# Second cross attention of a gated two-layer block: GpSimd's sum in four parts and later in its queue, VectorE's SBUF-only operations on other steps

## The chip, the cores and the metric

The kernel runs on one NeuronCore of one Trainium2 chip. The metric is the device time of one execution in microseconds. Before the change the median of three runs is 806.95 us (805.17 to 1085.4).

## The reference

Four residual updates of `x` (4 batches of 512 rows, 512 wide) with a context of the same 512 rows, 128 wide. The change touches the third, a causal attention with 16 query heads of width 32 over 4 key heads:

```python
x = x + tanh(g_xattn[0]) * _L0_xattn_ref(_layernorm(x), ctx, ...)
x = x + tanh(g_ffn[0]) * _L0_ffn_ref(_layernorm(x), ...)
x = x + tanh(g_xattn[1]) * _L1_xattn_ref(_layernorm(x), ctx, ctx, ...)
x = x + tanh(g_ffn[1]) * _L1_ffn_ref(_layernorm(x), ...)

def _L1_xattn_ref(q, k, v, q_norm_w, k_norm_w, w_out):
    q, k = _rms_norm(q, q_norm_w), _rms_norm(k, k_norm_w)
    # 16 query heads, 4 key heads; rotary embedding on q and k
    scores = einsum('bgnqd,bgkd->bgnqk', qg, k) / sqrt(32)
    attn = softmax(where(causal, scores, -1e30))
    return concat_heads(einsum('bgnqk,bgkd->bgnqd', attn, v)) @ w_out.T
```

The last update is a gated feed-forward layer whose weights are rounded to -1, 0 or 1 after division by their mean magnitude (`weight_quant`). That rounding of 12 pieces of weights runs beside the attention.

## The kernel before, in words

Each engine has its own program, written out in one loop over steps `u` (`xattn1`); engines meet at semaphores only. There are 16 groups (4 batches of 4 key heads), 11 steps to a group, 44 to a batch. In a step TensorE makes the causal scores of one unit (a 128-row query tile of 1, 2 or 4 heads), and VectorE reduces them to their negated maxima (`maximum`, L1740). There are two banks of scores, so the scores of step `u` wait for the maximum of step `u-2`. After a group's 11 units VectorE splits its maxima into two fp16 parts (`row_parts`, L1748), TensorE turns them to rows and ScalarE copies these four times beside the queries (`rows_out`, L1848). 15 steps behind the scores TensorE makes the same scores again, transposed and less the maximum, and ScalarE takes the exponential (`exponentials`, L1861) from one of three banks.

Behind that TensorE weighs the values (`weigh`), sums the columns (`total`, L2017) and projects a finished batch (`project`, L2033, steps 28 to 31 of the next one). For the column sums GpSimd first adds the weights of the first key tile to those of the second (`summed`, L1665): one add of 128 x 1536 numbers, which waits for the group's eighth exponential and for the column sums of the group before.

While one batch is attended the next is prepared (`prepare`): the keys' squares and scales, row statistics of `x` (L400), and then for each of four 128-row query tiles a chain: VectorE weights it (`weighted`, L420) and multiplies by the cosines (L429); GpSimd multiplies halves by the sines (L439, two) and adds (L445); ScalarE scales and casts (`query_heads`, L451); VectorE makes the third part, the cast's remainder (`query_parts`, L459). TensorE then turns two heads at a time into one bank, `tr`, which ScalarE empties (`turned_out`, L1840); the column sums use that bank too. The rounding of a piece of weights is ScalarE's scaling (L1878), VectorE's clip (L1775) and ScalarE's store (L1882); SP loads the pieces into two slots.

What sets the order is a set of step numbers: `WEIGHT_AT`, `HEADS_AT`, `PARTS_AT` for the query chain, `KEYS_SPLIT` and `STATS` for keys and statistics, `KEYS_OUT` and `HEADS_OUT` for the turns (steps are of the batch before; those before step 0 are done ahead, into banks that are still free), `QUANT_AT` and `QUANT_EVERY` for the weights. Each engine runs its instructions strictly in the order of the steps, and within a step in the order of the code, but an engine is not held to a step's time.

## Time and profile before

| | us |
|---|---|
| median of three runs | 806.95 |
| the profiled execution | 805.56 |
| its span | 803.8 |
| TensorE busy (matmuls) | 654.4 (81%) |
| VectorE busy | 639.3 (80%) |
| ScalarE busy | 616.9 (77%) |
| GpSimd busy | 387.5 (48%) |
| mean granted TensorE clock | 0.917 of full speed |

The stage that is changed runs from about 335 to 642 us of the span. In the section below, a row of stretches gives the stretch from:to and its width, then busy time (and instructions) of PE, PEld, DVE, ACT and POOL, the granted clock of PE, the share of time that DMA was busy, and GB/s. A row of a timeline gives start, duration, engine, line, operation, output<-input, shapes and count, and in brackets the idle time before it and who ended it. A row of a group by form ends with busy time and the mean duration in ns, then the idle time before them. A row of waits gives the total in us, how often, and the longest.

### The profile page before, as it was taken

How to read it: one execution, taken by the hardware profiler on the slowest of the kernel's cores; microseconds unless marked ns; L12 is line 12 of the kernel's file. 1: busy time of each engine (PE TensorE's matmuls, PEld its weight loads, DVE VectorE, ACT ScalarE, POOL GpSimd, SP SyncE). 2: the span in 40 equal slices, each digit the busy share in tenths (PEclk: the TensorE clock that was granted, in tenths of full speed). 3: DMA queues.
4: the chain of work that ended last, by engine and by line, in shares of the span. 5: the costliest groups of instructions: out<-in, count | busy, mean ns of one | idle time of the engine just before them, and what ended most of it. 6: DMA issues, size and time to landing. Idle time of an engine off the chain costs nothing. (4 is left out here: it accounts for less than half of the span.)

```text
span 803.8 us, 13366 instructions
## 1 busy us (share of the span) xinstructions
PE 654.4 (81%) x4982; PEld 353.3 (44%) x4982; DVE 639.3 (80%) x979; ACT 616.9 (77%) x845; POOL 387.5 (48%) x494
## 2 busy tenths in 40 slices
PE   8863276777767776678989988798999979999996
PEld 6431133333324332445555555455555534555553
DVE  3689999999999899898687587856645439999994
ACT  3787699899778898378996588649965626988885
POOL 1116516476597668367266136521211415666652
PEclk9986589799879997868999999899999989999999
DMA  8900220000000000432232012112210000001011
GB/s 308 406 13 0 97 61 2 0 1 1 0 1 0 1 1 1 151 121 73 83 113 87 1 38 73 51 37 77 80 40 2 2 37 0 27 28 40 27 41 52
DMA packets 21904, 43.70 MB, mean 54 GB/s; under 512 B 3920, under 2 KB 8528, under 8 KB 21072
## 3 DMA queue, kind: packets, MB, share of 16 engines
q1 hardware_dynamic: 21840, 42.85, 15.3%
q8 instruction: 40, 0.66, 0.3%
q14 instruction: 24, 0.20, 0.1%
HBM read 38.61 MB, written 4.19 MB: 53 GB/s over the span
## 5 line engine op out<-in xcount | busy, mean ns | idle before, releaser
L1740 DVE TENSOR_REDUCE c_nmax<-c_s 128x1 f32<-128x384 f32 (+3 forms) x176 | 108.3, 633 | 71.2 <-PE c_s L1960 70.9
L1861 ACT ACTIVATE c_probs<-c_e 128x512 f32<-128x512 f32 (+1 forms) x176 | 93.2, 558 | 44.2 <-PE c_e L1990 43.4
L1665 POOL TENSOR_TENSOR c_psum<-c_probs 128x1536 f32<-128x1536 f32 x16 | 56.7, 3542 | 132.1 <-ACT c_probs L1861 132.1
L1418 PE MATMUL b_y<-w2q,b_q2T 128*128 128x512 bf16 x256 | 74.3, 445 | 41.6 <-ACT b_q2T L1318 20.5
L1957 PE MATMUL c_s<-c_kT,c_qaT 96*128 96x128 f16 (+3 forms) x256 | 73.4, 320 | 25.9 <-DVE c_nmax L1740 23.4
L2308 PE MATMUL d_gu<-gateq,d_xqT 128*128 128x512 bf16 (+1 forms) x384 | 83.5, 361 | 0.3
L1389 PE MATMUL b_up<-shared,b_xqT 128*128 128x512 bf16 x256 | 72.8, 411 | 2.5 <-ACT hidden L1284 2.5
L1988 PE MATMUL c_e<-c_qaT,c_kT 104*128 104x512 f16 (+3 forms) x256 | 70.7, 310 | 3.0 <-ACT c_qaT L1848 2.3
L1418 PEld LDWEIGHTS b_y<-w2q,b_q2T 128*128 128x128 bf16 x256 | 26.3, 109 | 80.4 <-issue 35.5
L1957 PEld LDWEIGHTS c_s<-c_kT,c_qaT 96*128 96x128 f16 x256 | 25.5, 101 | 72.4 <-DVE c_nmax L1740 50.3
L1960 PE MATMUL c_s<-c_mask,ident_b 128*128 128x128 bf16 x256 | 52.4, 229 | 0.0
L1990 PE MATMUL c_e<-ident_b,c_mask 128*128 128x128 bf16 x256 | 51.2, 225 | 0.0
L2308 PEld LDWEIGHTS d_gu<-gateq,d_xqT 128*128 128x128 bf16 x384 | 35.2, 97 | 35.9 <-issue 6.0
L439 POOL TENSOR_TENSOR c_xsin<-c_xw,ssin 128x256 f32<-128x256 f32 x32 | 31.7, 1011 | 38.3 <-DVE c_xw L420 38.3
L2243 ACT ACTIVATE d_sg<-d_gu,c_xsin 128x512 f32<-128x512 f32 (+1 forms) x48 | 31.2, 651 | 23.9 <-PE d_gu L2308 23.9
L2331 PE MATMUL d_y<-downq,d_q2T 128*128 128x512 bf16 x176 | 40.6, 379 | 4.0 <-ACT d_q2T L2268 4.0
L1848 ACT ACTIVATE c_qaT<-c_e,c_own 8x512 f16<-8x512 f16 x64 | 38.4, 668 | 4.8 <-PE c_e L1970 4.5
L1389 PEld LDWEIGHTS b_up<-shared,b_xqT 128*128 128x128 bf16 x256 | 26.4, 106 | 35.6 <-issue 13.8
L1094 DVE SCALAR_TENSOR_TENSOR b_h<-b_h,b_rstd,b_ln_b 128x2048 f32<-128x2048 f32 x16 | 38.4, 2398 | 2.3 <-POOL b_rstd L1211 2.2
L2147 DVE SCALAR_TENSOR_TENSOR d_h<-d_gu,c_xsin,d_sg 128x512 f32<-128x512 f32 (+1 forms) x48 | 33.6, 700 | 6.5 <-ACT d_sg L2243 6.3
L1086 DVE SCALAR_TENSOR_TENSOR b_h<-hidden,b_nmu,b_ln_g 128x2048 f32<-128x2048 f32 x16 | 37.6, 2348 | 0.0
L1102 DVE TENSOR_REDUCE b_mx<-b_h 128x1 f32<-128x2048 f32 x16 | 36.5, 2284 | 0.4
(246 smaller groups left out, 1822.2 us busy)
## 6 DMA issues: line engine op xcount, KB each, us to landing
c_stage<-in_gateT SPq DMA_DIRECT2D x16, 704.0 KB, 4.0
c_stage<-in_downT SPq DMA_DIRECT2D x6, 768.0 KB, 4.4
xs<-in_x SPq DMA_DIRECT2D x4, 1024.0 KB, 14.3
a_w1f<-in_w1T SPq DMA_DIRECT2D x2, 2048.0 KB, 16.5
hidden<-in_w2T SPq DMA_DIRECT2D x2, 2048.0 KB, 22.3
out<-xs SPq DMA_DIRECT2D x16, 256.0 KB, 2.0
b_ln_g<-in_ln_g SPq DMA_DIRECT2D x1, 1024.0 KB, 4.8
b_ln_b<-in_ln_b SPq DMA_DIRECT2D x1, 1024.0 KB, 7.0
```

Of the source, the lines that this page charges most:

```text
L1094: nc.vector.scalar_tensor_tensor(out=h2[:, n % H2S, :], in0=h2[:, n % H2S, :], scalar=rstd[:, n:n + 1], in1=ln_b[:], op0=ALU.mult, op1=ALU ...
L1389: nc.tensor.matmul(up_ps[k][:, m * DIM:(m + 1) * DIM], xqT[:, n % 4, c, :], w1q[:, c, at:at + DIM], start=(c == 0), stop=False)
L1418: last = nc.tensor.matmul(y_ps[:], q2T[:, n % 2, c, :], w2q[:, c, :], start=(c == 0), stop=(c == IC - 1))
L1665: nc.gpsimd.tensor_tensor(psum[:], region(slot, 0)[:, :, P:], region(slot, 1), ALU.add).then_inc(psum_ready, 1)
L1740: nc.vector.tensor_reduce(nmax[:, G % 2, i, n:n + heads], s_ps[u % 2][:, 0:heads * (i + 1) * P].rearrange("p (n k) -> p n k", n=heads), ax ...
L1861: nc.scalar.activation(probs[:, G % 2, at:at + width], e_ps[fill % 3][:, 0:width], ACT.Exp).then_inc(e_read, 1)
L1957: nc.tensor.matmul(s_ps[u % 2][:, m * width:(m + 1) * width], qaT[0:AUG, grp * GROUP + n + m, i * P:(i + 1) * P], kT[0:AUG, b % 2, grp, 0: ...
L1960: last = nc.tensor.matmul(s_ps[u % 2][:, m * width + i * P:(m + 1) * width], ident_b[:], mask[:], start=False, stop=True)
L1988: nc.tensor.matmul(e_ps[fill % 3][:, m * width:(m + 1) * width], kT[0:FULL, b % 2, grp, k * P:(k + 1) * P], qaT[0:FULL, h + m, k * P:], st ...
L1990: last = nc.tensor.matmul(e_ps[fill % 3][:, m * width:m * width + P], mask[:], ident_b[:], start=False, stop=True)
L2308: last = nc.tensor.matmul(gu_ps[part % 2][:, half, 0:WIDTHS[k]], xqT[:, n % 2, c, :], gateq[:, c, at:at + WIDTHS[k]], start=(c == 0), stop ...
L2331: last = nc.tensor.matmul(y_ps[:], q2T[:, n % 2, c, :], downq[:, c, :], start=(c == 0), stop=(c == NC1 - 1))
```

## The change

The sum becomes four adds of 128 x 384, one per head of the group, issued four steps later in GpSimd's order; TensorE waits for all four. The clips stand at steps 8 and 2 of a group, their scaling two steps ahead (one before) and their store two behind (three before); the first is at step 96 instead of 87, the last at 156 instead of 164. Weighting, heads, third parts, key split, statistics and head turns get other steps, and one head turn less is done ahead of the stage (its copy on VectorE goes).

```diff
-    SUM_AT, SUM_EVERY, QUANT_AT, QUANT_EVERY = 4, 6, 86, 7
+    SUM_AT, SUM_EVERY = 4, 6
+    CLIP_AT = [96 + PER * (q // 2) + 5 * (q % 2) for q in range(NP)]
+    SUMMED = LAG + 11
...
-    KEYS_OUT, HEADS_OUT = (24, 26), (35, 38, 40, 45, 48, 51, 60, 63)
+    KEYS_OUT, HEADS_OUT = (24, 26), (39, 41, 45, 47, 50, 52, 60, 63)
...
-    early_ps = [bank[:].bitcast(fp16) for bank in (e_ps[0], e_ps[1], e_ps[2], y_ps, av_ps)]
-    EARLY_BY = ("dve", "act", "dve", "act", "dve")
+    early_ps = [bank[:].bitcast(fp16) for bank in (e_ps[0], e_ps[1], e_ps[2], y_ps)]
+    EARLY_BY = ("dve", "act", "dve", "act")
...
-        KEYS, KEYS_SCALED, KEYS_TURNED, KEYS_SPLIT = 3, 6, 8, 18
-        STATS = 9
-        WEIGHT_AT = (16, 20, 26, 28)
-        HEADS_AT, PARTS_AT = (20, 24, 29, 31), (21, 27, 30, 32)
+        KEYS, KEYS_SCALED, KEYS_TURNED, KEYS_SPLIT = 3, 6, 8, 14
+        STATS = 13
+        WEIGHT_AT = (18, 22, 29, 33)
+        HEADS_AT, PARTS_AT = (20, 24, 31, 35), (21, 25, 32, 36)
...
-                nc.gpsimd.tensor_tensor(psum[:], region(slot, 0)[:, :, P:], region(slot, 1), ALU.add).then_inc(psum_ready, 1)
+                for n in range(GROUP):
+                    nc.gpsimd.tensor_tensor(psum[:, n, :], region(slot, 0)[:, n, P:], region(slot, 1)[:, n, :],
+                                            ALU.add).then_inc(psum_ready, 1)
...
-                G, r = group(u - LAG - 7)
+                G, r = group(u - SUMMED)
...
-                q, r = (u - QUANT_AT) // QUANT_EVERY, (u - QUANT_AT) % QUANT_EVERY
-                if r == 1 and 0 <= q < NP:
-                    clip(q)
+                if u in CLIP_AT:
+                    clip(CLIP_AT.index(u))
...
-                if 0 <= q < NP and r == 0:
-                    scale_piece(q)
-                if 0 <= q < NP and r == 4:
-                    store_piece(q)
+                if u + 2 in CLIP_AT:
+                    scale_piece(CLIP_AT.index(u + 2))
+                if u - 2 in CLIP_AT:
+                    store_piece(CLIP_AT.index(u - 2))
...
-                pe.wait_ge(psum_ready, G + 1)
+                pe.wait_ge(psum_ready, GROUP * (G + 1))
```

GpSimd, from the second half of batch 1 into batch 2 (`c_psum` is the sum, `c_ck` and `c_cq` the scales of keys and queries, `c_ksq` and `c_xsin` turned halves, `c_turned` a turned query tile), before:

```order
L445 TENSOR_TENSOR c_turned<-c_turned,c_xsin 128x512
L1665 TENSOR_TENSOR c_psum<-c_probs 128x1536 x2
L355 TENSOR_TENSOR c_ck<-c_vk,minus_half 128x4
L371 TENSOR_TENSOR c_ksq<-c_xk,cos 128x128
L374 TENSOR_TENSOR c_xsin<-c_xk,ssin 128x4x16 x2
L413 TENSOR_TENSOR c_cq<-c_vq,minus_half 128x4
```

and with the change:

```order
L445 TENSOR_TENSOR c_turned<-c_turned,c_xsin 128x512
L1668 TENSOR_TENSOR c_psum<-c_probs 128x384 x4
L355 TENSOR_TENSOR c_ck<-c_vk,minus_half 128x4
L1668 TENSOR_TENSOR c_psum<-c_probs 128x384 x4
L371 TENSOR_TENSOR c_ksq<-c_xk,cos 128x128
```

The second of the two sums now stands behind the scale of the next batch's keys, and the scale of the queries no longer stands among the turns of the keys.

ScalarE, steps 99 to 104 of batch 2 (`c_probs` are exponentials, `c_qaT<-c_e` the row copies, `c_stage` a piece of weights being scaled, `gateq` being stored), before:

```order
L1861 ACTIVATE c_probs<-c_e 128x384 x2
L1861 ACTIVATE c_probs<-c_e 128x512
L1848 ACTIVATE c_qaT<-c_e,c_own 8x512 x4
L1878 ACTIVATE c_stage<-c_stage,c_winv 128x1408
L1861 ACTIVATE c_probs<-c_e 128x512 x4
```

and with the change:

```order
L1864 ACTIVATE c_probs<-c_e 128x384
L1881 ACTIVATE c_stage<-c_stage,c_winv 128x1408
L1864 ACTIVATE c_probs<-c_e 128x512
L1851 ACTIVATE c_qaT<-c_e,c_own 8x512 x4
L1864 ACTIVATE c_probs<-c_e 128x512 x2
```

The scaling of the second piece stood behind the row copies and now stands ahead of them; its clip on VectorE is at step 101 in both.

VectorE, steps 107 to 113 of batch 2 (`c_nmax` are the maxima, `c_xw` a weighted query tile, `c_turned` its product with the cosines, `shared` from `c_turned` a third part), before:

```order
L1740 TENSOR_REDUCE c_nmax<-c_s 128x1 x2
L420 SCALAR_TENSOR_TENSOR c_xw<-xs,c_mv,qw 128x512
L429 TENSOR_TENSOR c_turned<-c_xw,cos 128x512
L1775 TENSOR_SCALAR c_stage<-c_stage 128x1408
L1740 TENSOR_REDUCE c_nmax<-c_s 128x1
L1748 CAST c_nparts<-c_nmax 128x16
L1750 TENSOR_TENSOR c_nparts<-c_nmax,c_nparts 128x16
L459 SCALAR_TENSOR_TENSOR shared<-c_turned,c_cq,shared 128x16x32
L1740 TENSOR_REDUCE c_nmax<-c_s 128x4
L1757 RECIPROCAL shared<-c_tr 128x128
L1740 TENSOR_REDUCE c_nmax<-c_s 128x2 x2
```

and with the change:

```order
L1744 TENSOR_REDUCE c_nmax<-c_s 128x1
L1779 TENSOR_SCALAR c_stage<-c_stage 128x1408
L1744 TENSOR_REDUCE c_nmax<-c_s 128x1 x2
L1752 CAST c_nparts<-c_nmax 128x16
L1754 TENSOR_TENSOR c_nparts<-c_nmax,c_nparts 128x16
L459 SCALAR_TENSOR_TENSOR shared<-c_turned,c_cq,shared 128x16x32
L1744 TENSOR_REDUCE c_nmax<-c_s 128x4
L1761 RECIPROCAL shared<-c_tr 128x128
L420 SCALAR_TENSOR_TENSOR c_xw<-xs,c_mv,qw 128x512
L429 TENSOR_TENSOR c_turned<-c_xw,cos 128x512
L1744 TENSOR_REDUCE c_nmax<-c_s 128x2 x2
```

The second query tile's weighting has left step 108, ahead of the first tile's third part (step 109), for step 110, behind it; the clip has left step 108 for 107.

## Rows read from the trace of the kernel before

**Rows 1.** Stretches: eight half batches, cut where VectorE's maxima of their first steps start.
```profile
335.52:362.76 27.24, 19.36 (x136) 10.94 (x134) 25.46 (x49) 19.84 (x30) 14.33 (x22) 0.71 0.43 147
362.76:393.11 30.35, 28.08 (x348) 17.30 (x349) 20.96 (x37) 27.40 (x44) 13.93 (x8) 0.92 0.25 77
393.11:426.06 32.95, 29.40 (x382) 18.41 (x380) 29.34 (x53) 30.22 (x50) 20.98 (x24) 1.00 0.32 105
426.06:468.78 42.72, 41.27 (x393) 23.35 (x394) 26.60 (x49) 25.65 (x42) 13.63 (x8) 1.00 0.10 33
468.78:508.74 39.96, 30.93 (x380) 18.46 (x378) 33.31 (x57) 34.92 (x52) 25.73 (x24) 0.94 0.18 56
508.74:555.11 46.37, 43.40 (x389) 25.05 (x390) 28.91 (x45) 28.24 (x40) 10.83 (x7) 0.94 0.17 54
555.11:586.08 30.97, 28.38 (x369) 17.51 (x367) 19.26 (x35) 30.32 (x44) 7.68 (x2) 1.00 0.24 78
586.08:625.31 39.23, 37.90 (x317) 19.74 (x319) 20.72 (x34) 22.06 (x36) 6.88 (x2) 1.00 0.07 22
```

**Rows 2.** Waits from 335 to 626 us: the scores' weight loads.
```profile
PEld c_s L1957 <- DVE c_nmax L1740: 50.3, 58, 4.3
```

**Rows 3.** Timeline of VectorE in batch 2; the last row is from batch 3.
```profile
490.44 1.39 DVE L1775 TENSOR_SCALAR c_stage<-c_stage 128x1408 f32<-128x1408 f32 x1 [2.76 <-ACT c_stage L1878]
...
493.75 0.74 DVE L420 SCALAR_TENSOR_TENSOR c_xw<-xs,c_mv,qw 128x512 f32<-128x512 f32 x1
494.52 0.69 DVE L429 TENSOR_TENSOR c_turned<-c_xw,cos 128x512 f32<-128x512 f32 x1
...
504.85 3.97 DVE L459 SCALAR_TENSOR_TENSOR shared<-c_turned,c_cq,shared 128x512 f16<-128x512 f32 x1
...
538.76 0.75 DVE L459 SCALAR_TENSOR_TENSOR shared<-c_turned,c_cq,shared 128x512 f16<-128x512 f32 x1 [1.32 <-ACT shared L451]
...
541.44 2.33 DVE L1775 TENSOR_SCALAR c_stage<-c_stage 128x1408 f32<-128x1408 f32 x1
...
572.21 0.90 DVE L1775 TENSOR_SCALAR c_stage<-c_stage 128x1536 f32<-128x1536 f32 x1
```

**Rows 4.** Timeline of ScalarE ahead of the clip at 490.44.
```profile
486.52 2.40 ACT L1848 ACTIVATE c_qaT<-c_e,c_own 8x512 f16<-8x512 f16 x4
488.94 1.47 ACT L1878 ACTIVATE c_stage<-c_stage,c_winv 128x1408 f32<-128x1408 f32 x1
```

**Rows 5.** Timeline of GpSimd: a sum of batch 2 and one of batch 3.
```profile
504.85 3.41 POOL L1665 TENSOR_TENSOR c_psum<-c_probs 128x1536 f32<-128x1536 f32 x1
...
572.16 4.24 POOL L1665 TENSOR_TENSOR c_psum<-c_probs 128x1536 f32<-128x1536 f32 x1 [12.96 <-ACT c_probs L1861]
```

**Rows 6.** Timeline of TensorE behind the third part at 504.85.
```profile
509.47 0.40 PE L1957 MATMUL c_s<-c_kT,c_qaT 96*128 96x256 f16 x1 [4.11 <-DVE c_nmax L1740]
```

**Rows 7.** Groups by form of GpSimd, 329 to 642 us.
```profile
L439 POOL TENSOR_TENSOR c_xsin<-c_xw,ssin 128x256 f32<-128x256 f32 x24 | 24.7, 1046 | 26.6 <-DVE c_xw L420 26.6
L445 POOL TENSOR_TENSOR c_turned<-c_turned,c_xsin 128x512 f32<-128x512 f32 x12 | 16.8, 1402 | 0.9
...
L1230 POOL TENSOR_TENSOR xs<-xs,b2g 128x512 f32<-128x512 f32 x1 | 1.3, 1261 | 3.3 <-DVE xs L1131 3.3
```

**Rows 8.** DMA issues of the page: count, KB each, median us to landing.
```profile
c_stage<-in_downT SPq DMA_DIRECT2D x6, 768.0 KB, 4.4
```

**Rows 9.** Groups by form of ScalarE, 329 to 642 us.
```profile
L1840 ACT ACTIVATE c_qaT<-c_tr 96x1024 f16<-96x1024 f16 x29 | 29.6, 1019 | 4.8 <-PE c_tr L1944 4.7
L451 ACT ACTIVATE shared<-c_turned,c_cq 128x1024 f16<-128x1024 f32 x12 | 13.8, 1148 | 0.8 <-issue 0.8
...
L1882 ACT ACTIVATE gateq<-c_stage 128x1408 bf16<-128x1408 f32 x8 | 11.0, 1379 | 0.1
```

**Rows 10.** Timeline of VectorE in batch 1: the maximum of step 36.
```profile
456.98 0.56 DVE L1740 TENSOR_REDUCE c_nmax<-c_s 128x1 f32<-128x384 f32 x1 [0.89 <-PE c_s L1960]
```

**Rows 11.** Groups by form of VectorE, 329 to 642 us: the third parts.
```profile
L459 DVE SCALAR_TENSOR_TENSOR shared<-c_turned,c_cq,shared 128x512 f16<-128x512 f32 x12 | 14.7, 1221 | 2.1 <-ACT shared L451 2.1
```

More of the change, by code:

```diff
@@ L1910, in _ @@
                     magnitudes(m)
-                q, r = (u - QUANT_AT) // QUANT_EVERY, (u - QUANT_AT) % QUANT_EVERY
-                if 0 <= q < NP and r == 0:
-                    scale_piece(q)
-                if 0 <= q < NP and r == 4:
-                    store_piece(q)
+                if u + 2 in CLIP_AT:
+                    scale_piece(CLIP_AT.index(u + 2))
+                if u - 2 in CLIP_AT:
+                    store_piece(CLIP_AT.index(u - 2))
                 if INPUTS_AT + 3 <= u < INPUTS_AT + 5:
```

## The prediction

> **What bounds the kernel now.** I read the stage that the change touches (second cross attention, 335 to 642 us of the span) half a batch at a time, since its halves have different limits. A batch is 44 steps, its halves begin at steps 0 and 22, and each row of [rows 1] is one half. Width less busy time is an engine's idle time. TensorE idles 7.9, 2.3, 3.6, 1.4, 9.0, 3.0, 2.6 and 1.3 us in the eight halves: 31 us, nearly all that this stage can give back. The second halves of batches 1 to 3 are TensorE's own (41.27 of 42.72 us in the first of them). The first half of batch 0 is VectorE's (25.46 of 27.24). The first half of batch 3 is ScalarE's (30.32 of 30.97). The outlier is batch 2: 39.96 and 46.37 us where batch 1, with one clip instead of six, took 32.95 and 42.72; its granted clock is 0.94 instead of 1.00.
>
> Next the waits. TensorE's weight loads for the scores stand behind VectorE's maxima for 50.3 us [rows 2] (part of it behind matmuls still running, so more than the 31). The scores of a step need the maximum of two steps earlier, so whatever VectorE is stuck in lets TensorE go on for one or two steps and then stops it.
>
> Third, VectorE's timeline at the two large stops of batch 2 [rows 3]. At 490.44 a clip has waited 2.76 us for ScalarE's scaling of that piece, which stood behind the four row copies of 2.40 us [rows 4]. At 504.85 the third part of the first query tile took 3.97 us, where the last tile's at 538.76 took 0.75; GpSimd's sum started in the same moment and ran 3.41 us [rows 5]. TensorE then stood for 4.11 us [rows 6]. A smaller one is the clip at 541.44: 2.33 us against 0.90 of a longer piece at 572.21.
>
> **The change part by part.** *Sum in four.* No row has a 128x384 add on GpSimd. Between a 128x512 add of 1.26 us [rows 7] and the 128x1536 of 3.41 us [rows 5] lies 2.1 ns an element, so 0.99 us a part and 4.0 for four, 0.5 us more per group. Bounds: 3.4 (no cost of an instruction) and 5.0 (four at 1.26). GpSimd is busy at most 25.73 of 39.96 us [rows 1]. The column sums on TensorE (step 32 of a group) come six steps after the new place (26) instead of ten; a step is 1.3 us (TensorE's 28.4 over 22 steps in batch 3), so 7.8 us stand against 4 to 5. Costed at nothing; without that cover it is 0.5 us a group, 8 in all. VectorE gains: an operation that meets the sum waits for a part, at most 1.0 us, not 3.4.
>
> *Four steps later.* GpSimd does not count steps; it runs until a semaphore holds it. The sum moves in time only where another GpSimd operation now stands ahead of it, as the order shows for the key and query scales. In batch 3 there is none, so there the sum still starts at step 0 of its group, and the clips now at step 2 fall on its end.
>
> *Clips.* Scaling moves from one step ahead of the clip to two. In batch 2 that puts the scaling that held the clip for 2.76 us ahead of the row copies, so that wait goes; ScalarE is late next, below. A piece is scaled seven steps, some 9 us, after its slot was stored (ten before); a load lands in 4.4 us [rows 8], so SP's queue hides.
>
> *Query tiles.* From the weighting to the third part lie three steps for all four tiles (five, seven, four and four before). The chain is 0.74 of weighting [rows 3], two half turns of 1.05 and an add of 1.40 on GpSimd [rows 7], 1.15 on ScalarE [rows 9]: 5.4 us against 3.9 for three steps, so some 1.5 us that VectorE waits at the third part with TensorE one or two steps ahead. Only steps 28 to 31 have room for it, where TensorE's projections leave VectorE most of the 16 to 18 us that it idles in a second half [rows 1]. The last tile leaves such a place (step 28) for step 33: 0.74 and 0.69 us [rows 3] where VectorE's slack is 0.89 us [rows 10].
>
> *Turned heads.* One fewer before the stage, one more in the first half of each batch, one fewer in its second half: 1.02 us of ScalarE [rows 9] go to where it has 2.7, 5.0 and 0.65 us idle [rows 1]. At the start this saves between nothing and one copy, 1.02; I take nothing, as TensorE still waits for ScalarE's last copy.
>
> The sum, with the bounds in brackets:
> - Batch 0: the first half loses the second tile's weighting (0.74 + 0.69) and part of its collisions (1.22 on the mean against 0.75 a third part [rows 3, 11]), and waits for a chain: -1.0. The second half has 9.4 us of VectorE idle for the weighting, and three chains: +0.5. Together **-0.5** (-2 to +2).
> - Batch 1, first half: at most ScalarE's idle 2.7 less the turn of 1.02 can go; the chain at 18 to 21 and the closer turns eat it: **0** (-1.7 to +1.5). Second half: at 33 VectorE is 1.43 us longer with 0.89 of slack, 0.5 late; then the chain's wait, of which about 0.7 reaches TensorE: **+1.2** (0 to +3).
> - Batch 2, first half: both stops go (2.8, and 3.97 - 0.75 = 3.2 less at most 1.0), but ScalarE's idle 5.0 less 1.0 for the turn caps it: **-4.0** (-4 to -1). Second half: 1.4 from the clip at 541; and the clock. A mean of 0.94 over the batch's 86 us is 10.4 us at 1.2 GHz; TensorE stood in 4.1 of them, the other 6.3 cost 3.1. I take 2.2 of these back, and 0.9 for the last tile's chain off: **-2.7** (-5 to 0).
> - Batch 3, first half: ScalarE gets a turn (1.02) and eight scalings and stores for seven (counted by their steps; 1.47 and 1.38 us [rows 4, 9], so 1.4 more), with 0.65 idle: +1.8. The second half has one pair of them less to wait for: -0.8. Together **+1.0** (0 to +4).
>
> -0.5 + 0 + 1.2 - 4.0 - 2.7 + 1.0 = -5.0. The profiled execution took 805.56 us around a span of 803.8; it stands 0.2% under the median of 806.95. 805.56 - 5.0 = 800.6: **801 us**.
>
> *A rule against the change.* A third part or weighting meets GpSimd's turns as well as its sum: the third parts' mean of 1.22 [rows 11] against 0.75 is 5.6 us over twelve, of which the sum explains 3.2. Splitting the sum leaves the rest. In the row at 572.16 the sum took 4.24 us and the clip that started 0.05 us later ran its 0.90 undisturbed [rows 3, 5]. The Trainium skill (SBUF — State Buffer, "SBUF: two separate sides") says that VectorE and GpSimd share a port pair as an exclusive lock, held for the whole instruction by the one that starts first. By that rule the clip should have waited, and the three clips on step 2 in batch 3 would wait up to 1.0 us each; by the row they wait nothing. The trace disagrees on who yields, and I go by the row.
>
> **The rivals.** *The three-step chain becomes the bound (slower).* Ten chains lie outside the projections (four in batch 0, three each in batches 1 and 2), 1.5 us each, 15 us. It decides where VectorE's lateness passes the one or two steps (1.3 to 2.6 us) that TensorE is ahead; clips and row copies that stand between add to it. With two thirds uncovered 10 us come on top of the sum, 1 of which is in it already: 810. For it: the third part at 538.76, four steps behind its weighting and under projections, waited 1.32 us for ScalarE [rows 3]. Against: the look-ahead of TensorE. *ScalarE binds throughout (no change).* Its queue is so full in the first halves (30.22, 34.92, 30.32) that the stops of batch 2 come back as its own waits: of the 6.7 in batch 2 only 1.5 stays: 805.8. *All of it is hidden (faster).* The late tiles cost nothing and the clock stays at 2.4 GHz: 1.2 and 0.9 for the chains and the last 0.9 of the clock off 800.6: 797.6; with batch 3 even, 796.6. *The change does not do what it says in batch 3*, with the lock as the page has it: three clips of 1.0 us there, under 11.7 us of VectorE idle [rows 1], a third of which is in the way: 802.
>
> **How the numbers follow.** Forecast 50%, ScalarE bound 19%, chain bound 14%, all hidden 12%, the lock in batch 3 5%. Each case is some 3 us wide. The range is 794.5 to 809.5: the upper end leaves out half of the chain case, the lower a little of the hidden one and what the bounds of batch 2 allow beyond. A measurement of this kernel tells 2% from no change, 16 us either way, so under 791 or over 823. Nothing but all lower bounds together reaches the one (4%), nothing but every chain uncovered with ScalarE bound as well the other (4%); within 2% 92%.
>
> **What would show it.** In the profile after: batch 2's halves near 36 and 43.7 us, no wait of a clip over 1 us for ScalarE in its first half, no third part over 2 us, a clock of 0.97 or more there; four adds of about 1.0 us per group; VectorE idle before the third parts at step 36 until ScalarE's heads; batch 3's first half nearer 33 us with ScalarE without a pause. I am wrong if the stops in batch 2 stay (then ScalarE, not the collision, held them), or if batches 0 and 1 each grow by over 2 us (then the chain binds).

## The result, and the profile after

The changed kernel takes 820.74 us (median of four runs, 815.74 to 822.11) against 806.06 of the kernel before beside it: a ratio of 1.018, 95% interval [1.0159, 1.0202]. The forecast was 801, so it is 14.7 us slower where 5 less were expected. Its profiled execution took 821.11 us around a span of 819.3. One execution of the kernel before (1085.4 us) and one of the run e12 below (3477.21) stand far above the others, and the ratios leave them out.

The stretches of the changed kernel, cut as in [rows 1] (the last one ends at the start of the last maximum):

```profile
335.43:361.30 25.87, 19.86 (x144) 12.09 (x142) 22.67 (x47) 19.16 (x28) 10.43 (x18) 0.73 0.46 154
361.30:398.14 36.84, 30.16 (x344) 16.86 (x342) 22.73 (x38) 28.57 (x47) 18.15 (x17) 0.86 0.26 81
398.14:430.97 32.83, 29.70 (x386) 18.73 (x384) 28.11 (x52) 28.67 (x46) 18.86 (x26) 1.00 0.25 74
430.97:477.18 46.21, 40.88 (x386) 22.90 (x387) 26.30 (x49) 25.86 (x44) 18.16 (x17) 1.00 0.13 38
477.18:512.90 35.72, 30.36 (x390) 18.91 (x388) 31.27 (x54) 30.74 (x46) 20.81 (x26) 1.00 0.14 42
512.90:562.95 50.05, 44.10 (x384) 23.07 (x382) 29.31 (x49) 34.78 (x48) 19.20 (x17) 0.93 0.21 64
562.95:597.01 34.06, 28.36 (x378) 18.16 (x377) 20.48 (x34) 32.93 (x46) 9.10 (x8) 1.00 0.29 94
597.01:635.45 38.44, 37.15 (x296) 19.17 (x294) 19.05 (x32) 18.45 (x33) 8.18 (x8) 1.00 0.00 1
```

Against [rows 1] the first halves of batches 0, 1 and 2 moved by -1.4, -0.1 and -4.2 us, and batch 3's by +3.1. The second halves of batches 0, 1 and 2 grew by 6.5, 3.5 and 3.7. From the last cut to the end of the span it takes 183.85 us; before, counted from the same step, 179.15. These are the two places of the loss: the second halves, 13.7 us, and the tail, 4.7. Part of it is the granted clock: in batch 0's second half it fell from 0.92 to 0.86, and TensorE is busy 30.16 us there instead of 28.08 with nearly as many matmuls (344 and 348).

What left and what came is in two views. The groups of VectorE by form, the third parts and the clips:

```profile
L459 DVE SCALAR_TENSOR_TENSOR shared<-c_turned,c_cq,shared 128x512 f16<-128x512 f32 x12 | 10.9, 905 | 16.7 <-ACT shared L451 16.6
L1779 DVE TENSOR_SCALAR c_stage<-c_stage 128x1408 f32<-128x1408 f32 x8 | 7.7, 963 | 0.0
```

The third parts became shorter, 905 ns on the mean against 1221 [rows 11], and no clip waits for ScalarE any more (0.0 us of idle time before the clips). In exchange VectorE waits 16.6 us for the head casts; before it was 2.1 [rows 11]. By the view of waits (total, count, longest) that is at ten of the twelve third parts:

```profile
DVE shared L459 <- ACT shared L451: 16.6, 10, 3.1
```

### The profile page after: what moved, and what is told of

Read it like the earlier page. It is cut to its first block and busy times, and to the rows that moved or that the text cites. A ratio compares the mean times of both kernels' runs of the same rounds, so it can differ in the third digit from the quotient of the medians.

```text
span 819.3 us, 13381 instructions
## 1 busy us (share of the span) xinstructions
PE 650.7 (79%) x4948; PEld 353.6 (43%) x4982; DVE 632.4 (77%) x978; ACT 618.4 (75%) x846; POOL 398.9 (49%) x542
## 5 line engine op out<-in xcount | busy, mean ns | idle before, releaser
L1418 PE MATMUL b_y<-w2q,b_q2T 128*128 128x512 bf16 x254 | 68.7, 420 | 42.2 <-DVE b_q2T L1122 22.7
L1668 POOL TENSOR_TENSOR c_psum<-c_probs 128x384 f32<-128x384 f32 x64 | 67.9, 1092 | 66.0 <-ACT c_probs L1864 66.0
L2310 PE MATMUL d_gu<-gateq,d_xqT 128*128 128x512 bf16 (+1 forms) x369 | 80.6, 360 | 2.7 <-issue 2.2
L1389 PE MATMUL b_up<-shared,b_xqT 128*128 128x512 bf16 x242 | 70.2, 411 | 4.2 <-ACT hidden L1284 3.1
L1389 PEld LDWEIGHTS b_up<-shared,b_xqT 128*128 128x128 bf16 x256 | 26.2, 105 | 35.6 <-issue 13.7
```

The source lines that it names most:

```text
L1389: nc.tensor.matmul(up_ps[k][:, m * DIM:(m + 1) * DIM], xqT[:, n % 4, c, :], w1q[:, c, at:at + DIM], start=(c == 0), stop=False)
L1418: last = nc.tensor.matmul(y_ps[:], q2T[:, n % 2, c, :], w2q[:, c, :], start=(c == 0), stop=(c == IC - 1))
L1668: nc.gpsimd.tensor_tensor(psum[:, n, :], region(slot, 0)[:, n, P:], region(slot, 1)[:, n, :], ALU.add).then_inc(psum_ready, 1)
L2310: last = nc.tensor.matmul(gu_ps[part % 2][:, half, 0:WIDTHS[k]], xqT[:, n % 2, c, :], gateq[:, c, at:at + WIDTHS[k]], start=(c == 0), stop ...
```

## The experiments

All times are medians; the kernel before, run beside each, took 804.8 to 806.1 us. The experiments form a ladder from the kernel before to the changed one. From the second row on, one edit lies between neighbours; the price of an edit depends on what already stands, as the runs below show. Some of the differences are as small as the spread of a version's own executions, and the clock has a part in them: the second half of batch 1 takes 49.15 us in e4's profile, at a granted clock of 0.90, and 46.21 in the changed kernel's, at 1.00, with the same order of work there.

| version | us | step |
|---|---|---|
| before | 804.9 | |
| clips on new steps, sum in four parts at the old step | 801.10 | -3.8 |
| key parts at 14, statistics at 9 to 13 | 797.96 | -3.1 |
| first three head turns at 38, 40, 42 (35, 38, 40) | 802.36 | +4.4 |
| last two tiles at their new steps | 808.51 | +6.2 |
| first two tiles weighted at 18 and 22 | 812.91 | +4.4 |
| second third part at 25 instead of 27 | 813.02 | +0.1 |
| head turns at the change's steps | 812.54 | -0.5 |
| sums four steps later, but for the last group | 817.05 | +4.5 |
| last group's sum later too: the changed kernel | 820.74 | +3.7 |

### The clips and the four adds

**e1**: the new clip steps alone; **e2**: the four adds alone; **e7**: both.

```diff
-    SUM_AT, SUM_EVERY, QUANT_AT, QUANT_EVERY = 4, 6, 86, 7
+    SUM_AT, SUM_EVERY = 4, 6
+    CLIP_AT = [96 + PER * (q // 2) + 5 * (q % 2) for q in range(NP)]
```


> The kernel before with the clips' new steps alone (scaling two steps ahead, store two behind). If the clips are what helped in the first half of batch 2 of the changed kernel (39.96 to 35.72 us), most of that comes here too: 801 to 803 us in all, no wait of a clip for ScalarE over 1 us in batch 2. If the gain came from the sum in parts or from the query tiles' new steps, batch 2 stays near 86 us and the time near 806. If the denser scalings are what made batch 3's first half slower (30.97 to 34.06), it is 2 to 3 us longer here as well.

```diff
-                nc.gpsimd.tensor_tensor(psum[:], region(slot, 0)[:, :, P:], region(slot, 1), ALU.add)
+                for n in range(GROUP):
+                    nc.gpsimd.tensor_tensor(psum[:, n, :], ...)
```


> The kernel before with the sum in four adds at its old step. If the collision of VectorE with a long sum costs what the trace shows (third part 3.97 us, clip 2.33 us), 2 to 4 us go: 802 to 804. If four adds of 1.0 us only make GpSimd longer, 806 to 808.

> The kernel before with the clips' new steps and the sum in four at its old step, nothing else. If the two gains are separate they add up: 799 to 800. If the clips have already left the sums, the sum in four gives nothing more: 801.7 as with the clips alone.

Measured: 801.72 us (0.9957 [0.9937, 0.9977]), 803.88 (0.9981 [0.9963, 1.0000]) and 801.10 (0.9954 [0.9937, 0.9970]). The clips are a real gain; the four adds by themselves are at most a small one, and beside the clips nothing that shows. The first half of batch 2 takes 34.98 us with the clips alone and 38.72 with the four adds alone, against 39.96 before.

### The last group's sum

**e4**: the changed kernel with the last of sixteen sums at its old step.

```diff
-                if r == 0 and 0 <= G < GROUPS:
+                if r == 0 and 0 <= G < GROUPS - 1:
                     summed(G)
+                if u == LAG + 7 + PER * (GROUPS - 1):
+                    summed(GROUPS - 1)
```


> The changed kernel with the last group's sum alone at its old step, ahead of the next layer's input scales. If the queue on GpSimd is the cause of the tail, TensorE's gap of 4.58 us ahead of the last column sums goes, the tail falls from 183.9 to about 179 us and the time from 820.7 to 815 or 816. If the cause is another, it stays at 820.

Measured: 817.05 us (814.52 to 818.75), 3.7 under the changed kernel; the tail went from 183.85 to 179.72 us. GpSimd's timeline in the changed kernel, and TensorE's there:

```profile
650.06 0.93 POOL L275 TENSOR_TENSOR c_xsin<-c_xsin,minus_half 128x1 f32<-128x1 f32 x1 [7.76 <-DVE c_xsin L256]
...
653.65 3.84 POOL L1668 TENSOR_TENSOR c_psum<-c_probs 128x384 f32<-128x384 f32 x4
```
```profile
657.60 0.65 PE L2019 MATMUL c_tr<-c_probs,shared 128*32 128x128 f32 x8 [4.61 <-issue]
```

At the later step GpSimd first has the scales of the next layer's inputs, and for these it waits 7.76 us for VectorE's row statistics. The sum ends at 657.5, and TensorE's column sums, which wait for it, start 0.1 later after 4.61 us without work. With the sum at its old step GpSimd has it first:

```profile
649.96 4.34 POOL L1668 TENSOR_TENSOR c_psum<-c_probs 128x384 f32<-128x384 f32 x4 [6.76 <-ACT c_probs L1866]
654.24 0.10 POOL L244 MEMSET c_xsin<- 128x1 f32 x1
```
```profile
654.41 0.43 PE L2021 MATMUL c_tr<-c_probs,shared 128*32 128x128 f32 x8 [0.32 <-issue]
```

Here TensorE waits 0.32 us. This part of the loss is shown by the traces; the times of the two versions' single executions overlap.

### Which other part costs: sums, chain or turns

**e3**: one sum, four steps later, nothing else. **e8**: the head turns' new steps alone.

```diff
-                G, r = group(u - LAG - 7)
+                G, r = group(u - LAG - 11)
```


> The kernel before with the one long sum four steps later. If the last group's sum is held behind the next layer's input scales on GpSimd, the stretch from the last maximum to the end grows by 4 to 5 us as in the changed kernel, and the time is 809 to 812. If that tail came from something else (the clock alone, or the query chain), it stays at 179 us.

```diff
-    KEYS_OUT, HEADS_OUT = (24, 26), (35, 38, 40, 45, 48, 51, 60, 63)
+    KEYS_OUT, HEADS_OUT = (24, 26), (39, 41, 45, 47, 50, 52, 60, 63)
```


> The kernel before with the turned heads' new steps alone (one fewer ahead of the stage, one more in each first half). If ScalarE's fuller queue in the first halves is a cost of its own, batch 3's first half goes from 30.97 to about 32.5 us, batch 1's and 2's by 0.5 to 1, their second halves lose 0.4 each: 806 to 808. If TensorE is ahead far enough, nothing changes: 805.

Measured: 815.9 us (1.0136 [1.0101, 1.0171]) and 816.09 (1.0142 [1.0120, 1.0163]). Each alone costs over 10 us, about three quarters of the whole loss; they came out 4 and 8 us above what was expected at most. In e3's profile the second half of batch 0 grew by 4.6 us, the first half of batch 1 by 4.7 and the tail by 2.5. In e8's (812.11 us, the fastest of its five) the first half of batch 3 took 37.88 us instead of 30.97 and the rest hardly changed: TensorE waits for emptied turns there, and a clip that starts 0.68 us into a long sum takes 3.56 us. The changed kernel has -0.1 and +3.1 us in these first halves of batches 1 and 3, so the two prices can't be added up to its loss.

**e5**: the changed kernel with the old query chain (and the last sum at its old step). **e6**: the new chain with the third parts of the second and last tile two steps later.

```diff
-        KEYS, KEYS_SCALED, KEYS_TURNED, KEYS_SPLIT = 3, 6, 8, 14
-        STATS = 13
-        WEIGHT_AT = (18, 22, 29, 33)
-        HEADS_AT, PARTS_AT = (20, 24, 31, 35), (21, 25, 32, 36)
+        KEYS, KEYS_SCALED, KEYS_TURNED, KEYS_SPLIT = 3, 6, 8, 18
+        STATS = 9
+        WEIGHT_AT = (16, 20, 26, 28)
+        HEADS_AT, PARTS_AT = (20, 24, 29, 31), (21, 27, 30, 32)
```


> The changed kernel with the steps of the query tiles, the key split and the statistics as before, and the last group's sum at its old step; clips, sum in four and later, and turned heads stay changed. If the query tiles' shorter distances make the second halves longer (36.84, 46.21, 50.04 us against 30.34, 42.71, 46.37), those halves fall back to some 31, 43 and 45 and the time to 803 to 806. If the sum's later place does it (the single later sum alone took 34.95 us in the second half of batch 0), they stay long and the time is 812 or more.

```diff
-        HEADS_AT, PARTS_AT = (20, 24, 31, 35), (21, 25, 32, 36)
+        HEADS_AT, PARTS_AT = (20, 24, 31, 35), (21, 27, 32, 38)
```


> The changed kernel with the third parts of the second and fourth query tile two steps later (27 and 38 instead of 25 and 36), and the last group's sum at its old step; weighting and heads keep their new steps. If the loss is VectorE waiting at the third parts for ScalarE's heads (gaps of 1.5 to 3.1 us) with later maxima queued behind, those gaps shrink under 0.5 us and the second halves of batches 0 to 2 lose 2 to 3 us each: 808 to 811. If the loss is ScalarE's own queue (heads and key turns behind the row copies) or GpSimd's, the gaps move to TensorE's waits for ScalarE and the time stays within 2 us of the same kernel with the third parts at 25 and 36 (817).

Measured: 813.4 and 811.23 us, against 817.05 with neither: 3.7 and 5.8 us back. So without the chain the later sums and the turns still cost 12.3 us over e7's 801.10. In e6 VectorE's wait at the third parts fell from 15.8 us (e4) to 4.3. Not all of the 5.8 us is that wait. In the profiles the second halves of batches 0 and 2 are 0.9 and 0.6 us shorter than e4's, and that of batch 1 is 0.9 shorter than the changed kernel's at the same clock (45.29 for 46.21); e4's own 49.15 there is the one at the low clock. So at most some 2.4 us of the gain lie at the third parts, and the rest can't be told from the clock. By the starts of the maxima none of it is the second tile's in batch 0: both runs are at 10.88 us of the half at step 28.

**e9**: the changed kernel with all sums at the old step. **e10**: that, with the head turns at 38, 40, 42, 45, 48, 51, 60, 63. **e11**: these turns with the later sums (but for the last).

```diff
-    SUMMED = LAG + 11
+    SUMMED = LAG + 7
```


> The changed kernel with the sum's four adds back at their old steps (seven instead of eleven behind the scores) for every group; the new query chain, the new steps of the turned heads and the new clips stay. Theory A (the later sum is what made the second halves long: GpSimd's four adds stand ahead of the tile work of step 25 to 29 and all behind it moves): 801 to 804 us, as the clips and the four adds alone gave 801.1, and the second halves of batches 0 and 1 come back to 30 to 31 and 42 to 44 us. Theory B (the new steps of chain and turned heads cost by themselves, with the third parts waiting for ScalarE's head casts): 809 to 815 us, second halves 34 to 36 and 44 to 46 us. In both the tail from the last group's first maximum is 178 to 180 us.

> As the run before it, with the eight head turns back at about their old steps (38, 40, 42, 45, 48, 51, 60, 63; the old first one, 35, can't stand ahead of the last third part at 36). So clips, four adds at the old steps and the new query chain alone. Theory A (the later sum is the cost): 801 to 804 us. Theory B in its form that the turned heads' steps cost (alone they made 816.1 of 805): 801 to 804 us here but 809 to 815 us in the run before it. Theory B in its form that the chain costs, the third parts waiting for ScalarE: 808 to 812 us here too, with VectorE's gaps ahead of the third parts still 1 to 3 us each.

> The changed kernel with the last group's sum at its old step and the eight head turns back at about their old steps (38, 40, 42, 45, 48, 51, 60, 63); the later sums and the new chain stay. Against 817.05 us with the new turn steps. If the turns' steps cost 10 us by themselves wherever the rest stands: 805 to 809 us, batch 1's first half and batch 2's second half (40 to 46 us) shorter. If they only fit the new chain and cost nothing there: 815 to 818 us. If they were needed there, since the last third part now comes at step 36 and the first turn right behind it: 818 to 822 us.

Measured: 812.54 (1.0090 [1.0074, 1.0106]), 813.02 (1.0099 [1.0081, 1.0117]) and 817.86 us (1.0155 [1.0140, 1.0170]). The chain without later sums and at either set of turns costs 11.4 and 11.9 us over e7's 801.10. The later sums cost 4.5 and 4.8 us on top of it. Between the two sets of turns there is no difference here.

### Which half of the chain

**e12**: e7 with the key parts and statistics moved; **e13**: the tiles, casts and third parts instead, with the turns of e10.

```diff
-        KEYS, KEYS_SCALED, KEYS_TURNED, KEYS_SPLIT = 3, 6, 8, 18
-        STATS = 9
+        KEYS, KEYS_SCALED, KEYS_TURNED, KEYS_SPLIT = 3, 6, 8, 14
+        STATS = 13
```


> The clips and the four adds at their old steps (801.1 us) with one half of the new query chain alone: the parts of the keys at step 14 instead of 18, the row statistics at 9 to 13 instead of 5 to 9. Weighted tiles, GpSimd's turns, head casts, third parts and head turns stand as before. Theory K (this half gives what the first halves win with the whole chain, 1.4 to 2.7 us in each of four, and the other half costs): 793 to 798 us, first halves near 26.1, 30.8, 33.2, 32.5 us, second halves near 30.3, 43.3, 44.9. Theory M (the first halves win because the first tile's work moved from step 16 to 18 and on, and this half gives nothing): 800 to 803 us. If this half is the costly one: 808 us or more.

> The other half alone: clips and four adds at the old steps, key parts at 18 and statistics at 5 to 9 as before, and the new steps of the weighted tiles (18, 22, 29, 33), head casts (20, 24, 31, 35) and third parts (21, 25, 32, 36), with head turns at 38, 40, 42, 45, 48, 51, 60, 63. Theory K: this half costs all that the whole chain costs and more, 813 to 818 us, with the three second halves 35 to 36, 46 to 48 and 49 to 51 us. If key parts and statistics are at fault: 801 to 804 us.

Measured: 797.96 us (0.9913 [0.9893, 0.9932]) and 816.25 (1.0139 [1.0124, 1.0154]). The keys' half is a gain, and e12 beats both kernels: 7.3 us under the one before, 22.8 under the changed one. The tiles' half, with the turns that it needs, is the whole cost of the chain.

### Is it the wait for the head casts?

**e14**: e10 with the second tile's third part back at 27.

```diff
-        HEADS_AT, PARTS_AT = (20, 24, 31, 35), (21, 25, 32, 36)
+        HEADS_AT, PARTS_AT = (20, 24, 31, 35), (21, 27, 32, 36)
```


> Clips, four adds at the old steps and the whole new chain (813.0 us), with the second third part at its old step 27 instead of 25, behind the head cast of step 24. In 813.0's trace VectorE waits 3.09 us in batch 0 for that cast, which stands behind the row copies (1.81 us) and a key turn-out (1.01 us) on ScalarE. Theory W (the third parts that follow their head casts by one step make VectorE wait and all maxima behind them late): the wait goes, and 2 to 4 us a second half with it: 804 to 809 us. Theory T (the two late tiles, weighted at 29 and 33, crowd the steps from 33 to 43 in front of the column sums, and the waits move behind step 30): 811 to 814 us, as the wait is made up for elsewhere.

Measured: 812.91 us against 813.02. The third parts by form, of e10 and of e14:

```profile
L459 DVE SCALAR_TENSOR_TENSOR shared<-c_turned,c_cq,shared 128x512 f16<-128x512 f32 x12 | 10.9, 905 | 16.4 <-ACT shared L451 16.2
```
```profile
L459 DVE SCALAR_TENSOR_TENSOR shared<-c_turned,c_cq,shared 128x512 f16<-128x512 f32 x12 | 10.8, 899 | 8.9 <-ACT shared L451 8.8
```

VectorE's wait fell from 16.2 to 8.8 us and the time did not move: of the second tile's 7.4 us of waiting, none shows on the path. In the second half of batch 1 the wait was 1.92 us, and both runs take 47.66 us for it. In e14's batch 0 VectorE stands 4.24 us without work ahead of the maximum of step 27 until TensorE's scores are there; so the wait had lain where VectorE idles anyway. The last tile's waits are left as they were here; e6 is the run that bears on them.

### The late tiles, the early turns

**e17**: e12 with the first three head turns at 38, 40 and 42. **e16**: that, with the last two tiles at their new steps. **e18**: e14 with the third tile back at 26, 29 and 30.

```diff
-    KEYS_OUT, HEADS_OUT = (24, 26), (35, 38, 40, 45, 48, 51, 60, 63)
+    KEYS_OUT, HEADS_OUT = (24, 26), (38, 40, 42, 45, 48, 51, 60, 63)
```


> The 797.96 us version with the first three head turns of each batch at 38, 40 and 42 instead of 35, 38 and 40, and no other edit. In the traces with these turns TensorE waits 2.25 us in batch 0 and 0.9 and 1.0 us in batches 1 and 2 for ScalarE's turn-out ahead of the column sums of step 43. If the turns cost by themselves: 797.96 + 4.2, so 801 to 804 us. If they cost only behind the late last tile, whose third part comes at 36: 797 to 799 us. If they are the whole cost of that half of the chain: 811 to 815 us.

```diff
-        WEIGHT_AT = (16, 20, 26, 28)
-        HEADS_AT, PARTS_AT = (20, 24, 29, 31), (21, 27, 30, 32)
+        WEIGHT_AT = (16, 20, 29, 33)
+        HEADS_AT, PARTS_AT = (20, 24, 31, 35), (21, 27, 32, 36)
```


> The 797.96 us version (clips, four adds at the old steps, key parts at 14, statistics at 9 to 13) with the last two tiles alone at their new steps (weighted 29 and 33, casts 31 and 35, third parts 32 and 36), the first two as before (16 and 20, 20 and 24, 21 and 27), and the head turns that this needs (38, 40, 42, 45, 48, 51, 60, 63). Theory T (the last two tiles left the stretch at steps 26 to 28, in which VectorE idles for TensorE anyway, for steps 29 to 36, in which it has no idle time): 810 to 815 us, with second halves 35 to 37, 46 to 48 and 49 to 51 us. Rival (the first two tiles' steps 18, 22 and 25 are the costly ones): 798 to 802 us. Rival (the head turns in front of the column sums are): as in the run with the turns alone.

> The 812.91 us version (whole new chain with the second third part at 27) with the third tile back at its old steps (weighted 26, cast 29, third part 30), the last one staying at 33, 35 and 36. Theory T (VectorE's idle time at step 26 and 27, 4.2 us in batch 0 where the third tile has left it, is where the third tile's 1.4 us of weighting belong): VectorE's idle time ahead of the maximum of step 27 falls from 4.2 to about 2.8 us, the step at 29 from 2.0 to 0.6 us, and the time by 1 to 2 us in each of three second halves, 807 to 810 us. If the last tile at 33 and 36 (2.1 and 2.8 us more in these steps) is all of the cost: 812 to 814 us.

Measured: 802.36 us (0.9964 [0.9948, 0.9981]), 808.51 (1.0039 [1.0022, 1.0055]) and 812.08 (1.0076 [1.0044, 1.0107]). The last spread from 807.35 to 814.93 and decides nothing.

The turns cost 4.4 us by themselves. ScalarE in e17, batch 0, with step 43's column sums due; then TensorE in e17 and in e12:

```profile
388.94 1.37 ACT L1873 ACTIVATE gateq<-c_stage 128x1408 bf16<-128x1408 f32 x1
...
391.14 0.49 ACT L1863 ACTIVATE c_probs<-c_e 128x384 f32<-128x384 f32 x1
391.51 1.03 ACT L1842 ACTIVATE c_qaT<-c_tr 96x1024 f16<-96x1024 f16 x1
```
```profile
392.60 0.65 PE L2018 MATMUL c_tr<-c_probs,shared 128*32 128x128 f32 x8 [2.25 <-ACT c_qaT L1842]
```
```profile
388.05 0.43 PE L2018 MATMUL c_tr<-c_probs,shared 128*32 128x128 f32 x8
```

The column sums use the bank that the turn of step 42 fills. ScalarE empties it behind a store and exponentials, and TensorE stands for 2.25 us. With the third turn at 40 there is no gap. In batches 1 and 2 the same wait is 0.91 and 1.00 us. The changed kernel has its third turn at 41, two steps ahead of the column sums, and still waits at this place, 1.40, 0.53 and 1.13 us in batches 0 to 2. The first of them:

```profile
395.80 0.43 PE L2019 MATMUL c_tr<-c_probs,shared 128*32 128x128 f32 x8 [1.40 <-ACT c_qaT L1843]
```

The two late tiles cost 6.2 us more; in the profiles the second halves of batches 0 to 2 grew by 2.8, 2.2 and 1.1. The starts of the maxima tell where. Up to that of step 33, e16 is within 0.3 us of e17 in all three batches, so moving the third tile costs nothing here. From step 33 to 34 it then takes 2.76 us instead of 1.46, and from 36 to 37 3.90 instead of 1.07 (3.59 in batch 2): these are the last tile's weighting and its third part. Of these some 4 us 1.7 to 2.4 are made up by step 43. VectorE behind the maximum of step 33 in batch 0, first e17, then e16:

```profile
380.08 1.22 DVE L1743 TENSOR_REDUCE c_nmax<-c_s 128x2 f32<-128x512 f32 x2
381.64 0.56 DVE L1743 TENSOR_REDUCE c_nmax<-c_s 128x1 f32<-128x384 f32 x1 [0.34 <-PE c_s L1961]
...
383.93 0.56 DVE L1743 TENSOR_REDUCE c_nmax<-c_s 128x1 f32<-128x384 f32 x1 [0.67 <-PE c_s L1961]
```
```profile
379.05 0.66 DVE L420 SCALAR_TENSOR_TENSOR c_xw<-xs,c_mv,qw 128x512 f32<-128x512 f32 x1
379.74 0.69 DVE L429 TENSOR_TENSOR c_turned<-c_xw,cos 128x512 f32<-128x512 f32 x1
380.35 1.75 DVE L1743 TENSOR_REDUCE c_nmax<-c_s 128x2 f32<-128x512 f32 x3
...
384.33 1.20 DVE L459 SCALAR_TENSOR_TENSOR shared<-c_turned,c_cq,shared 128x512 f16<-128x512 f32 x1 [1.64 <-ACT shared L451]
```

In e16 the last tile's weighting runs at 379.05 with no idle time around it. Its third part waits 1.64 us for the cast, in front of maxima. In e17 the same work stands at steps 28 to 32. In batches 1 and 2 TensorE projects there, and VectorE idles 1.2 to 3.2 us ahead of each maximum of steps 29 to 32. In batch 1 the third part follows one such wait, without any of its own:

```profile
452.65 0.69 DVE L1743 TENSOR_REDUCE c_nmax<-c_s 128x1 f32<-128x512 f32 x1 [2.64 <-PE c_s L1961]
...
454.49 0.75 DVE L459 SCALAR_TENSOR_TENSOR shared<-c_turned,c_cq,shared 128x512 f16<-128x512 f32 x1
```

The work is the same; it moved from a stretch that TensorE paces to one that VectorE paces. By e6 about 0.9 us of the price is the wait for the cast, in batch 0 as in batch 1.

The third tile's place does matter where the second's has changed too. In e18's profile batch 0's second half is 34.93 us against e14's 37.50, and those of batches 1 and 2 hardly differ. In e14, with the second tile weighted at 22, VectorE stands idle 4.24 us ahead of the maximum of step 27.

The first two tiles' new steps cost 4.4 us by the medians. Between e16's profile and e14's the first halves of batches 0 to 2 become 0.5 to 1.3 us shorter and the second ones 0.4, 1.8 and 2.9 longer, as the second tile's weighting moves from one into the other; another 1.2 us stands in batch 3, at a clock of 0.95 instead of 1.00. Why the second halves lose more than the first ones gain was not tested.

### The later sums without the new tiles

**e19**: e12 with the sums four steps later, the last group's left.

> The 797.96 us version (clips, four adds, key parts at 14, statistics at 9 to 13, tiles, casts and head turns as before) with the sums four steps later, the last group's left at its old step. With the new tiles the later sums cost 4.8 us (817.86 against 813.02): the sum of step 4 then ran while VectorE scaled the keys at step 6, and the four 128x128 operations there took 3.38 us instead of 1.13 in batch 1, with the maxima behind them late. If that is the cost, it comes here too: the four take 3 us or more in batches 1 and 2, first halves of batches 1 and 2 some 2 to 3 us longer (31.43 and 34.45 before), 802 to 806 us. If the later sums cost only together with the new tiles, or gain once the clips are out of their way: 795 to 799 us. If the third tile's turn, ahead of the sum at step 26, matters as well: second half of batch 0 over 33 us and 806 us or more.

Measured: 808.42 us (1.0047 [1.0030, 1.0064]), 10.5 over e12. First halves of batches 1 and 2 are 36.16 and 38.37 us against 31.43 and 34.45, the second half of batch 0 33.86 against 31.14, that of batch 2 43.85 against 46.60. The collision, in VectorE's and in GpSimd's timeline of e19:

```profile
402.71 3.38 DVE L360 SCALAR_TENSOR_TENSOR c_xk<-kctx,c_ck,kw 128x128 f32<-128x128 f32 x4
```
```profile
401.71 3.96 POOL L1667 TENSOR_TENSOR c_psum<-c_probs 128x384 f32<-128x384 f32 x4
```

The same pair in the changed kernel:

```profile
407.53 2.88 DVE L360 SCALAR_TENSOR_TENSOR c_xk<-kctx,c_ck,kw 128x128 f32<-128x128 f32 x4
```
```profile
406.04 3.97 POOL L1668 TENSOR_TENSOR c_psum<-c_probs 128x384 f32<-128x384 f32 x4
```

And the key scaling in the kernel before:

```profile
402.00 1.13 DVE L360 SCALAR_TENSOR_TENSOR c_xk<-kctx,c_ck,kw 128x128 f32<-128x128 f32 x4
```

Four steps later the sum stands at step 4 of a batch, and VectorE scales the keys at step 6: 2.9 to 3.4 us instead of 1.13, with the maxima behind. In e19 these 2.25 us are about half of what each of the two first halves grew by (4.7 and 3.9). By the starts of the maxima batch 1 loses 2.3 us at step 6, 1.5 at step 10 and 1.4 at step 16. At 16 the first tile's weighting and cosines meet the next sum, 1.51 and 1.37 us instead of e12's 0.74 and 0.69, which the new tile steps (18) keep clear of. What step 10 loses stays open.

In the changed kernel the collision is the same but its price is not: its first halves of batches 1 and 2 are only 0.5 and 0.7 us longer than those of e9, which has the sums at their old step and scales the keys in 1.13 us. Against e10, with the other turns, e11's are 3.3 and 3.2 us longer. What the later sums cost in the changed kernel, 4.5 us by the medians, is not tied to one place.

## Why the prediction was wrong, point by point

**Clips: right in the number, for a reason that holds in part.** The waits for ScalarE are gone, no third part takes over 2 us, and the first half of batch 2 fell by 4.2 us where 4.0 were forecast. But the prediction put the second of the two stops down to the long sum and its end to the four adds. In e1, where the sum is still one add, this third part takes 1.77 us and the half fell by 5.0: moving the clips alone ends both stops. Alone the clips gave 3.7 us of the 5 in the sum.

**Sum in four: right in its cost, and of no use beside the clips.** Estimated at 0.99 us a part; undisturbed four take 3.86, 0.97 each. An operation that meets the sum does wait for a part only: the five clips that run beside sums in e1 take 11.2 us together, and 5.7 in e7. The time hardly followed (801.72 and 801.10). And "an operation that meets the sum waits for a part" was priced for one operation; several short ones in a row wait for one part each, as the key scaling shows.

**Four steps later: a term is missing.** The prediction saw that the sum now stands behind GpSimd's key and query scales, and did not ask what VectorE does while it runs there. It cost 4.5 us by the medians. e4's profile has 2.9 of its growth over e9 in batch 1's second half, at the clock of 0.90, where the changed kernel needs 46.21 us and e9 46.20; so the sums' own share may be less. The prediction also looked at the stage only, up to the last maximum: the last group's sum, behind the next layer's scales, was not in the sum of terms at all, 3.7 us.

**Query tiles: the step that failed.** The wait at the third parts was sized well (ten chains of 1.5 us, 15 us; measured 16.6 at ten), and the second tile's share of it, 7.4 us, costs nothing (e14). What failed is the price of the last tile's move. The prediction noted that this tile leaves a place with room (step 28) for step 33, and charged 0.5 us late and 0.7 of the wait in batch 1's second half; 0.5 covered all of batch 0's. The terms said +0.5 for batch 0's second half, +1.2 for batch 1's, and 0.9 within batch 2's. The runs gave 2.8, 2.2 and 1.1 us for the last two tiles, all of it from the last one's new steps on, and 4.4 in all for the first two. For batch 0 the sum rested on the sentence that its second half has 9.4 us of VectorE idle for the weighting. In e17 VectorE has no idle time at all ahead of the maxima of steps 34, 35 and 37, and 0.34 ahead of step 36: both the weighting at 33 and the third part at 36 stand where the half has none of its idle time.

**Turned heads: the step that failed besides.** It counted ScalarE's copies by halves, 1.02 us each, and took nothing. The price is the bank: TensorE's column sums wait for its emptying, 2.25 us in batch 0 and 4.4 us of time in e17, and 1.40 us in batch 0 of the changed kernel.

**Key parts and statistics** had no term; they gave 3.1 us.

**Batch 3: right in kind.** Forecast +1.8 and -0.8 in its halves; +3.1 came in the first, ScalarE being busy 32.93 of 34.06 us, and -0.1 in the second, counted to the same step. TensorE waits 3.9 us in this first half for ScalarE to empty turns, at three places.

**The clock.** Forecast 2.2 us back in batch 2 at 0.97 or more. Its first half now stands at 1.00 instead of 0.94. Its second half, where the forecast had put the gain, stands at 0.93, TensorE busy 44.10 us for 43.40 [rows 1]: nothing came back there.

**The rivals.** The slower one, "the three-step chain becomes the bound", is on the side that came, and one of its signs (batches 0 and 1 each over 2 us longer) is met. Its mechanism, the uncovered wait, is not what the second tile shows (e14); at the last tile it is there, at some 0.9 us in each of batches 0 and 1 (e6), far from the 10 us of this rival. The other two, ScalarE binding throughout (805.8) and all hidden (797.6), lie on the other side of the measured time. The lock in batch 3 cost less than its 1.0 us a clip, but its mechanism holds, and the row by which the prediction set it aside was an exception. The kernel before had the counterexample: the clip at 541.44 took 2.33 us [rows 3], and it started 1.87 us into a sum.

```profile
539.57 3.45 POOL L1665 TENSOR_TENSOR c_psum<-c_probs 128x1536 f32<-128x1536 f32 x1 [14.97 <-ACT c_probs L1861]
```

The clip ended 0.75 us after that sum did. In e1, with the sum in one add, the three clips at step 2 in batch 3 wait like this and take 1.88, 2.70 and 2.17 us; the last section shows one. In the changed kernel a clip waits for the running part alone:

```profile
566.19 1.21 DVE L1779 TENSOR_SCALAR c_stage<-c_stage 128x1408 f32<-128x1408 f32 x1
...
583.43 0.96 DVE L1779 TENSOR_SCALAR c_stage<-c_stage 128x1536 f32<-128x1536 f32 x1
...
599.62 0.69 DVE L1779 TENSOR_SCALAR c_stage<-c_stage 128x1024 f32<-128x1024 f32 x1
```

All three had a sum running, from 563.74, 581.61 and 597.80. The first took 1.21 us where such clips take 0.88 beside nothing, so it waited 0.3 us; it started 0.53 us into the sum's third part. The other two started 0.86 us into a part, near its end, and took 0.96 and 0.69 where 0.95 and 0.69 are their times alone.

## What to carry to other kernels

Idle time of an engine in a stretch is no room until the steps are found at which it lies; weigh a moved operation by the idle time in front of its neighbours at the old place and at the new one, not by the half's total. A wait that a move adds costs nothing where the engine idles next anyway, as at the second tile; where it does not, wait and operation both delay what follows, as at the last tile. Whatever is moved later in an in-order queue is to be followed to the last iteration, past the stage, where other work stands in that queue.

## What the runs showed of the hardware that was not expected

In these runs a clip that starts while an add of GpSimd runs stands until that add has ended. One of e1's, beside a sum in one add:

```profile
565.42 3.45 POOL L1666 TENSOR_TENSOR c_psum<-c_probs 128x1536 f32<-128x1536 f32 x1 [12.83 <-ACT c_probs L1861]
```
```profile
566.99 2.70 DVE L1776 TENSOR_SCALAR c_stage<-c_stage 128x1536 f32<-128x1536 f32 x1
```

It ended 0.82 us after the sum; alone such a clip takes 0.95. Where both start within 0.05 us of each other it can be GpSimd that stands: the clip at 572.21 took its 0.90 us and the sum 4.24 [rows 3, 5].

Cutting the add in four therefore frees one operation of VectorE early, but not several short ones in a row. In e19's key scaling, four operations that need 1.13 us take 3.38 while four adds run 3.96: three of them take 1.1 us each, about one add, and the fourth 0.34. In e3, beside one long add, the first takes 2.59 us and the other three 0.34 each, so here the cut gains nothing. Maxima, which read scores, go on: 26 maxima of 384 columns that lie within adds of the changed kernel take 0.55 us on the mean, as do the 34 that meet none. The Trainium skill (SBUF — State Buffer, "Who interferes with whom") says that a VectorE instruction with two inputs in SBUF contends with a GpSimd instruction that reads SBUF, and that a reduction never does. The key scaling's and the third part's rows agree with the first (3.38 against 1.13; 3.97 for 0.75 in [rows 3]), the maxima with the second.

A gap in TensorE's work was followed by a low clock. The 4.61 us in the tail of the changed kernel are followed by a stretch at a granted clock of 0.53, near the lower level of 1.2 GHz, where e4 stands at 1.00 up to 658 us and 0.76 behind. It cost nothing that shows besides the gap: the gap is 4.3 us longer than e4's, and the tail as a whole 4.1.

```profile
657.60:671.00 13.40, 11.12 (x76) 7.35 (x77) 1.65 (x2) 3.08 (x4) 2.08 (x6) 0.53 0.16 55
```
```profile
636.52:658.00 21.48, 18.76 (x310) 12.14 (x309) 10.55 (x19) 12.05 (x24) 11.26 (x17) 1.00 0.01 3
658.00:672.00 14.00, 10.87 (x29) 5.05 (x29) 2.19 (x3) 3.77 (x5) 1.36 (x4) 0.76 0.15 53
```
